# A feed-forward kernel with a 7-product block multiply on 8 NeuronCores: k1 converted by wide GpSimd instructions, two operand sums moved to SBUF, a fifth weight block

## Chip, cores and metric

The kernel runs on all 8 NeuronCores of one Trainium2 chip. Each core takes 2 of the 16 batch entries (2 x 256 = 512 rows) and does the whole network for them; the cores don't talk to each other. The metric is the device time in microseconds (us) of the slowest core.

## What is computed

x is (16, 256, 256) float32, k0, k1, k2 are arrays of booleans, each standing for a weight of +1 or -1. Cut to what matters:

```python
scale = 1.0 / np.sqrt(256)
ys = cond * scale
d = rsqrt(einsum('bi,io->bo', ys * ys, weight * weight) + 1e-8)
h = einsum('bsi,io->bso', x * ys[:, None, :], weight) * d[:, None, :]

h = concatenate([h, -h], axis=-1)             # 256 -> 512
h = relu(s0 * (h @ pm1(k0))) * 2              # pm1(k) = where(k, 1.0, -1.0); k0 is 512 x 1024
h = relu(s1 * (h @ pm1(k1))) * 2              # k1 is 1024 x 1024
h = s2 * (h @ pm1(k2))                        # k2 is 1024 x 256
return x + h
```

## The kernel before, in words

The program is written out by hand for each engine (no scheduler): each engine runs its own list in order, and semaphores join the lists. 128 features lie on the partitions and the 512 rows of the core on the free axis (256 of batch entry 0, then 256 of entry 1). Every float32 operand is fed to TensorE in two parts, "hi" (rounded to the matmul's format) and "lo" (the rest), so each product is done twice with the same weights.

Stages: a modulated projection (lines 505 to 515), the first layer into PSUM banks 0 to 7 (lines 525 to 560; one bank holds one tile of 128 features by 512 rows), the middle layer, and the last layer in three pieces (loop over PIECES at the end of the tensor block).

The middle layer (k1, 1024 x 1024) is done as a 2 x 2 block multiply with seven products instead of eight. The input features are cut in halves 1 and 2 (4 tiles each), the rows in the two batch entries. The seven products run in the order p1, p2, p5, p6, p7, p3, p4 (`product`, lines 562 to 588). A product is 4 output tiles (m = 0..3) of 8 matmuls each (4 hi, 4 lo), in two pairs p = 0, 1; a pair fills one PSUM bank. Banks: Z (0, 1), W (2, 3), Y (4, 5), C22 (6, 7). p1 goes to Z, p2 to W, p5 to Y; p6 and p7 are added onto what Z holds, p3 onto Y, and p4 onto Z.

- Right operands (L261 makes hi on ScalarE, L384 makes lo on VectorE): b11, b21, b22 are relu'd first-layer tiles; t1 = b12 - b11 (L390), t3 = b22 - b12 (L395), t2 = t3 + b11 (L400), t4 = t2 - b21 (L406). T1 to T4 are written over the first-layer sums in PSUM; t3, t2 and t4 of pair 0 one after another in banks 4 and 5, those of pair 1 in banks 6 and 7. ScalarE keeps copies of relu'd tiles in SBUF: b1_kept (L277), b21_kept (L269).
- Left operands (weights): k1_sb holds k1 as uint8. GpSimd makes p1's block_a (L214), p2's block_b (L216) as k - 0.5, then p6's block_d = block_c - block_a (L220), p3's block_b = block_b - block_d (L225, in place, once p2 is done), p4's block_c (L229, once p5 is done), and the last layer's weights (L233). VectorE makes p5's block_c from two k1 blocks (function `s1`, L412, two instructions of 1024 elements between the operand sums) and p7's block_a as a difference of two k1 blocks (L461, four instructions after the C11 sums).
- PSUM holds running sums that must be copied before more is added to them: ScalarE (`keep`, L272) copies p1 (p1_kept), p5 (p5_kept) and p1 + p6 (p16_kept). p6 waits for p1_copied, p7 for p16_copied, p3 for p5_copied, each by pair. VectorE combines: C11 (L453) from W and p1_kept, then C22 (L467), C12 (L473), C21 (L478), and after each ScalarE makes its hi (L306, L315, L318, L321) and VectorE its lo (L446).
- ScalarE's list after the operands is fixed: p1_kept of pair 1, hi of t4 pair 1, hi of C11 pair 0 and 1 (L306, each waits for VectorE's L453), p5_kept twice, p16_kept twice (all L272), then C22 and so on.
- p5 writes bank 4, which holds t3, t2 and t4 of pair 0. So before p5 TensorE waits until t4 of pair 0 has its hi and lo (`free_of_t("t4", 1)`).

Of the kernel before, what the change touches and what calls it, by code (L numbers as in the profile page):

```python
# [51 lines left out]
def build(nc, small, x00, x01, x10, x11, k00, k01, k1, k2, out):  # L52
# [5 lines left out]
    with ctx:  # L58
# [265 lines left out]
        def _(dve):  # L324
# [84 lines left out]
            def s1(p):  # L409

                dve.wait_ge(k1_in[HB // 2 + p], 16)
                dve.scalar_tensor_tensor(wt1["p5"][:, pair(p)], k1_sb[:, HB + 2 * p:HB + 2 * p + 2, 0:HB], -1.0,  # L412
                                         k1_sb[:, HB + 2 * p:HB + 2 * p + 2, HB:KH],
                                         ALU.add, ALU.add).then_inc(wt1_made["p5"], 1)
# [219 lines left out]
```

## Time and profile before

| | us |
|---|---|
| median of 3 runs | 61.13 (61.01 to 64.97) |
| the profiled execution, its own time | 61.26 |
| span of its slowest core (core 7) | 59.5 |
| spans of the 8 cores | 57.8 to 59.5 |
| TensorE busy in that span | 53.0 |
| VectorE, GpSimd, ScalarE busy | 39.4, 29.5, 23.7 |

The span runs from the first to the last instruction of a core; some 1.8 us of the run's own time lie around it. In the rows below, PE is TensorE's matmul, PEld its weight load, DVE VectorE, ACT ScalarE, POOL GpSimd. "L384" is line 384 of the kernel. A row of a timeline is: start in us from the span's start, length in us, engine, line, operation, output<-inputs, shapes, count, and in brackets the idle time ahead of it and what ended it. Back-to-back instructions of one engine overlap a little in these records, so the distance between two starts says more than one length. A row of a view by stretch is: the stretch, its length, then busy time and count of instructions of PE, PEld, DVE, ACT and POOL, the granted clock of TensorE (1.00 is 2.4 GHz), the DMA share and GB/s. A row of instructions by line and shape ends in busy us, mean ns of one | idle us before them. Helpers record many operations on one line: L384 is the lo part of all of b11, b21, b22 and t1 to t4.

### The profile page before, as it was taken

To read this page: it belongs to the slowest core of one execution; us is meant where nothing else is said; L and a number is where in the kernel's file an instruction comes from. 1 tells how busy PE (TensorE), PEld (TensorE's weight loads), DVE (VectorE), ACT (ScalarE), POOL (GpSimd) and SP (SyncE) were. 2 spreads that over 40 slices of the span, in tenths; PEclk is the share of its full clock that TensorE was granted. 3 is DMA by queue.
4 is the path that set the end of the run, shared out by engine and by line. 5 is a ranking of instruction groups with operands and counts; after the bars stand their busy time and mean duration, and the time that the engine had idled before them with its cause. 6 is when DMAs were issued, how large, how long until landed. Compare 5 with 4: busy or idle time off the path is not lost.

```text
span 59.5 us, 973 instructions; the slowest of 8 cores (57.8 to 59.5 us)
## 1 busy us (share of the span) xinstructions
PE 53.0 (89%) x368; PEld 49.7 (84%) x368; DVE 39.4 (66%) x71; ACT 23.7 (40%) x42; POOL 29.5 (50%) x30
## 2 busy tenths in 40 slices
PE   4989999999999987780899999999999999999920
PEld 5968989988899976660999999999999998889900
DVE  0025459968799999999955779945685587632230
ACT  5422256098999406255444294404304434000000
POOL 1015000029999999999999999997000000000000
PEclk9999999999999999999955899999999999999999
DMA  0687989920000000000000000000000000001412
GB/s 0 105 275 117 265 278 321 322 94 0 0 0 0 0 0 0 0 0 0 6 0 0 0 11 0 0 0 0 0 0 0 0 0 0 11 0 62 159 43 88
DMA packets 2292, 3.21 MB, mean 54 GB/s; under 512 B 240, under 2 KB 1392, under 8 KB 2288
## 3 DMA queue, kind: packets, MB, share of 16 engines
q1 hardware_dynamic: 2288, 3.15, 17.9%
q8 instruction: 3, 0.05, 0.3%
q14 instruction: 1, 0.01, 0.1%
HBM read 2.63 MB, written 0.52 MB: 53 GB/s over the span
## 4 chain that ended last, share of the span: by engine, by line
PE 64%; DVE 16%; issue 6%; DMA 6%; ACT 4%; DVEq 0%
PE psum L574 35%; PE psum L551 16%; PE psum L505 6%; DMA small_sb<-in_small_dram 6%; DVE b_lo L384 6%; DVE block_c L412 3%; PE psum L539 3%; DVE t_lo L384 3%; PE psum L513 3%; ACT b_kept L277 2%; DVE psum L395 1%; DVE psum L406 1%; PE psum L501 1%; ACT t_hi L261 1%; DVE psum L390 1%
## 5 line engine op out<-in xcount | busy, mean ns | idle before, releaser
L214 POOL TENSOR_SCALAR block_a<-k_sb 128x512 fp32r<-128x512 uint8 x4 | 5.9, 1499 | 7.5 <-DVE wt L360 7.5
L446 DVE SCALAR_TENSOR_TENSOR h_lo<-psum,h_hi 128x512 fp32r<-128x512 f32 x8 | 5.5, 691 | 4.1 <-ACT h_hi L306 1.3
L551 PE MATMUL psum<-h_hi,wt 128*128 128x512 f32 (+1 forms) x36 | 8.0, 343 | 0.0
L551 PE MATMUL psum<-h_lo,wt 128*128 128x512 f32 (+1 forms) x36 | 7.9, 342 | 0.0
L574 PE MATMUL psum<-t_hi,block_c 128*128 128x256 f32 x32 | 6.0, 318 | 1.9 <-issue 1.9
L261 ACT ACTIVATE t_hi<-psum 128x512 fp32r<-128x512 f32 x8 | 4.8, 599 | 6.5 <-DVE psum L400 3.2
L574 PEld LDWEIGHTS psum<-t_hi,block_c 128*128 128x128 f32 x32 | 5.2, 226 | 2.1 <-issue 2.1
L551 PEld LDWEIGHTS psum<-h_lo,wt 128*128 128x128 f32 x36 | 5.8, 190 | 0.8
L216 POOL TENSOR_SCALAR block_b<-k_sb 128x512 fp32r<-128x512 uint8 x4 | 6.4, 1626 | 0.0
L551 PEld LDWEIGHTS psum<-h_hi,wt 128*128 128x128 f32 x36 | 5.8, 190 | 0.7
L574 PE MATMUL psum<-b_hi,block_b 128*128 128x256 f32 x32 | 5.4, 291 | 0.9 <-POOL block_b L216 0.9
L574 PE MATMUL psum<-t_lo,block_c 128*128 128x256 f32 x32 | 6.0, 316 | 0.0
L384 DVE SCALAR_TENSOR_TENSOR t_lo<-psum,t_hi 128x512 fp32r<-128x512 f32 x8 | 5.5, 683 | 0.7 <-ACT t_hi L261 0.7
L574 PEld LDWEIGHTS psum<-b_hi,block_b 128*128 128x128 f32 x32 | 4.4, 191 | 1.5 <-POOL block_b L216 0.9
L574 PEld LDWEIGHTS psum<-t_lo,block_c 128*128 128x128 f32 x32 | 5.2, 226 | 0.0
L574 PE MATMUL psum<-b_lo,block_b 128*128 128x256 f32 x32 | 5.1, 282 | 0.0
L225 POOL TENSOR_TENSOR block_b<-block_b,block_d 128x512 fp32r<-128x512 f32 x4 | 5.0, 1282 | 0.1
L220 POOL TENSOR_TENSOR block_d<-block_c,block_a 128x512 fp32r<-128x512 f32 x4 | 5.0, 1272 | 0.0
L384 DVE SCALAR_TENSOR_TENSOR b_lo<-psum,b_hi 128x512 fp32r<-128x512 f32 x6 | 4.1, 687 | 1.1 <-ACT b_kept L277 1.1
L272 ACT ACTIVATE p_kept<-psum,sign 128x512 f32<-128x512 f32 x6 | 4.0, 686 | 1.5 <-PE psum L574 1.5
L574 PEld LDWEIGHTS psum<-b_lo,block_b 128*128 128x128 f32 x32 | 4.4, 192 | 0.0
L492 DVE SCALAR_TENSOR_TENSOR y_sb<-psum,small_sb,x_sb 128x256 f32<-128x256 f32 (+1 forms) x3 | 1.7, 573 | 4.0 <-PE psum L551 4.0
(67 smaller groups left out, 99.1 us busy)
## 6 DMA issues: line engine op xcount, KB each, us to landing
k_sb<-in_k_dram SPq DMA_DIRECT2D x5, 256.0 KB, 6.8
x_sb<-in_x_dram SPq DMA_DIRECT2D x4, 128.0 KB, 4.3
k_sb<-in_k_dram SPq DMA_DIRECT2D x1, 384.0 KB, 5.7
small_sb<-in_small_dram SPq DMA_DIRECT2D x1, 259.5 KB, 3.3
out_dram<-y_sb SPq DMA_DIRECT2D x1, 256.0 KB, 2.2
out_dram<-y_sb SPq DMA_DIRECT2D x2, 128.0 KB, 1.7
k_sb<-in_k_dram SPq DMA_DIRECT2D x1, 128.0 KB, 5.1
```

The costliest lines, as they stand in the source:

```text
L214: pool.tensor_scalar(wt1["p1"][:, m], k1_block(0, 0, m), -0.5, None, ALU.add).then_inc(wt1_made["p1"], 1)
L216: pool.tensor_scalar(wt1["p2"][:, m], k1_block(0, 1, m), -0.5, None, ALU.add).then_inc(wt1_made["p2"], 1)
L220: pool.tensor_tensor(wt1["p6"][:, m], wt1["p5"][:, m].bitcast(fp32), wt1["p1"][:, m].bitcast(fp32), ALU.subtract).then_inc(wt1_made["p6"], 1)
L225: pool.tensor_tensor(wt1["p3"][:, m], wt1["p2"][:, m].bitcast(fp32), wt1["p6"][:, m].bitcast(fp32), ALU.subtract).then_inc(wt1_made["p3"], 1)
L261: act.activation(h1[name][0][:, pair(p)], sums, ACT.Relu if name[0] == "b" else ACT.Copy).then_inc(h1_high[name], 1)
L272: act.activation(kept[:, pair(p)], tiles_of(first, p), ACT.Copy, scale=sign1[:]).then_inc(copied, 1)
L384: dve.scalar_tensor_tensor(h1[name][1][:, pair(p)], sums, 0.0, h1[name][0][:, pair(p)].bitcast(fp32), ALU.max if name[0] == "b" else ALU.a ...
L412: dve.scalar_tensor_tensor(wt1["p5"][:, pair(p)], k1_sb[:, HB + 2 * p:HB + 2 * p + 2, 0:HB], -1.0, k1_sb[:, HB + 2 * p:HB + 2 * p + 2, HB:KH],
L446: dve.scalar_tensor_tensor(h2[1][tiles], sums, 0.0, h2[0][tiles].bitcast(fp32), ALU.max, ALU.subtract).then_inc(h2_split, 1)
L505: return pe.matmul(proj_bank(b, m), w_mod[:, b, kt, m * P:(m + 1) * P], x_sb[:, b, kt], start=(kt == 0), stop=(kt == KD - 1))
L551: mm = pe.matmul(sums, weights[kt], h[part][:, kt, a:z], start=(part == 0 and kt == 0), stop=(part == 1 and kt == kts - 1))
L574: mm = pe.matmul(sums, weights[:, m, kt], h[part][:, kt], start=(fresh and m % 2 == 0 and part == 0 and kt == 0), stop=(m % 2 == 1 and par ...
```

## The change

1. GpSimd makes p1's and p2's weights by two instructions each of 1024 elements per partition, with two operations (times 1.0, minus 0.5), where there were four of 512 with one operation. p4's weights are two instructions of 1024 instead of four of 512.
2. GpSimd makes p5's weights too: one TENSOR_SCALAR of 2048 elements (k - 1), then four TENSOR_TENSOR additions of 512. VectorE's `s1` (two instructions of 1024) is gone.
3. T2 and T4 of pair 0 are written to a new SBUF tile t24 and read from there. p5 now waits for t2 of pair 0 to be made instead of t4's hi and lo.
4. p7's weights (k11 - k21) go to a fifth block, block_e, and VectorE makes them (`s3`) between the last operand parts, ahead of C11. Before, they went to block_a after C11.
5. ScalarE's and VectorE's lists of the t operands are in another order: t3 of both pairs first, then t2, then t4. p1_kept of pair 1 comes after hi of t4 pair 1.
6. y_sb lies over b21_kept, to make room.

```diff
-        block_a, block_b, block_c, block_d = (sb(f"block_{i}", [P, HB, HB, P], fp32r) for i in "abcd")
+        block_a, block_b, block_c, block_d, block_e = (sb(f"block_{i}", [P, HB, HB, P], fp32r) for i in "abcde")
...
-               "p7": block_a, "p3": block_b, "p4": block_c}
+               "p7": block_e, "p3": block_b, "p4": block_c}
...
+        t24 = sb("t24", [P, 2, SEQ])
...
-        y_sb = sb("y_sb", [P, KD, ROWS])
+        y_sb = b21_kept[:].rearrange("p (m t) s -> p m (t s)", m=KD)
...
+        def t24_of(p):
+            return h1_sums(1, 1, 1) if p else t24[:]
...
-            for m in range(HB):
-                pool.tensor_scalar(wt1["p1"][:, m], k1_block(0, 0, m), -0.5, None, ALU.add).then_inc(wt1_made["p1"], 1)
+            for i, name in enumerate(("p1", "p2")):
+                for p in range(PAIRS):
+                    pool.wait_ge(k1_in[p], 16)
+                    pool.tensor_scalar(wt1[name][:, pair(p)], k1_sb[:, pair(p), HB * i:HB * (i + 1)], 1.0, -0.5,
+                                       ALU.mult, ALU.add).then_inc(wt1_made[name], 1)
+            for i in range(K1_LOADS // 2, K1_LOADS):
+                pool.wait_ge(k1_in[i], 16)
+            pool.tensor_scalar(wt1["p5"][:], k1_sb[:, HB:KH, HB:KH], 1.0, -1.0, ALU.mult, ALU.add).then_inc(k22_less_1, 1)
+            pool.wait_ge(k22_less_1, 1)
             for m in range(HB):
-                pool.tensor_scalar(wt1["p2"][:, m], k1_block(0, 1, m), -0.5, None, ALU.add).then_inc(wt1_made["p2"], 1)
-            pool.wait_ge(wt1_made["p1"], HB)
+                pool.tensor_tensor(wt1["p5"][:, m], k1_sb[:, HB + m, 0:HB], wt1["p5"][:, m].bitcast(fp32),
+                                   ALU.add).then_inc(wt1_made["p5"], 1)
+            pool.wait_ge(wt1_made["p1"], PAIRS)
             for m in range(HB):
-                pool.wait_ge(wt1_made["p5"], m // 2 + 1)
+                pool.wait_ge(wt1_made["p5"], m + 1)
...
             high_of_t("t3", 0, h1_sums(1, 0, 1))
-            high_of_t("t2", 0, h1_sums(1, 0, 1))
+            high_of_t("t3", 1, h1_sums(1, 1, 1))
+            high_of_t("t2", 0, t24_of(0))
             act.wait_ge(sign_made, 1)
             act.wait_ge(product_done["p1"], 1)
             keep(p1_kept, Z, 0, p1_copied)
-            high_of_t("t3", 1, h1_sums(1, 1, 1))
-            high_of_t("t4", 0, h1_sums(1, 0, 1))
             high_of_t("t2", 1, h1_sums(1, 1, 1))
+            high_of_t("t4", 0, t24_of(0))
+            high_of_t("t4", 1, h1_sums(1, 1, 1))
             act.wait_ge(product_done["p1"], 2)
             keep(p1_kept, Z, 1, p1_copied)
-            high_of_t("t4", 1, h1_sums(1, 1, 1))
...
             def t2(p):
+
                 dve.wait_ge(h1_split["t3"], p + 1)
-                dve.tensor_tensor(h1_sums(1, p, 1), h1_sums(1, p, 1), b1_kept[:, pair(p), cols(0)],
+                dve.tensor_tensor(t24_of(p), h1_sums(1, p, 1), b1_kept[:, pair(p), cols(0)],
                                   ALU.add).then_inc(t_made["t2"], 1)
...
-                dve.tensor_tensor(h1_sums(1, p, 1), h1_sums(1, p, 1), b21_kept[:, pair(p)],
+                dve.tensor_tensor(t24_of(p), t24_of(p), b21_kept[:, pair(p)],
                                   ALU.subtract).then_inc(t_made["t4"], 1)
...
+            def s3(m):
+                dve.wait_ge(k1_in[(HB + m) // (KH // K1_LOADS)], 16)
+                dve.tensor_tensor(wt1["p7"][:, m], k1_sb[:, m, 0:HB], k1_sb[:, HB + m, 0:HB],
+                                  ALU.subtract).then_inc(wt1_made["p7"], 1)
...
             t3(0)
-            s1(0)
             low_of("b21", 1, h1_sums(1, 1, 0))
+            low_of("b22", 1, h1_sums(1, 1, 1))
+            t3(1)
             low_of("t3", 0, h1_sums(1, 0, 1))
             t2(0)
-            s1(1)
-            low_of("b22", 1, h1_sums(1, 1, 1))
-            t3(1)
-            low_of("t2", 0, h1_sums(1, 0, 1))
-            t4(0)
             low_of("t3", 1, h1_sums(1, 1, 1))
             t2(1)
-            low_of("t4", 0, h1_sums(1, 0, 1))
+            low_of("t2", 0, t24_of(0))
+            t4(0)
             low_of("t2", 1, h1_sums(1, 1, 1))
             t4(1)
+            s3(0)
+            low_of("t4", 0, t24_of(0))
+            s3(1)
             low_of("t4", 1, h1_sums(1, 1, 1))
+            s3(2)
+            s3(3)
...
-            dve.wait_ge(product_done["p1"], PAIRS)
-            dve.wait_ge(wt1_made["p6"], HB)
-            for i in range(K1_LOADS):
-                dve.wait_ge(k1_in[i], 16)
-            for m in range(HB):
-                dve.tensor_tensor(wt1["p7"][:, m], k1_sb[:, m, 0:HB], k1_sb[:, HB + m, 0:HB],
-                                  ALU.subtract).then_inc(wt1_made["p7"], 1)
...
-            product("p5", Y, True, lambda p: free_of_t("t4", 1))
+            product("p5", Y, True, lambda p: pe.wait_ge(t_made["t2"], 1))
```

VectorE, from t2 of pair 0 to the second C11 sum, before (t_lo and b_lo are the lo parts, block_c p5's weights, the line with p_kept is C11):

```order
L400 TENSOR_TENSOR psum<-psum,b_kept 128x2x256
L412 SCALAR_TENSOR_TENSOR block_c<-k_sb 128x1024
L384 SCALAR_TENSOR_TENSOR b_lo<-psum,b_hi 128x512
L395 SCALAR_TENSOR_TENSOR psum<-psum,b_kept 128x2x256
L384 SCALAR_TENSOR_TENSOR t_lo<-psum,t_hi 128x512
L406 TENSOR_TENSOR psum<-psum,b_kept 128x2x256
L384 SCALAR_TENSOR_TENSOR t_lo<-psum,t_hi 128x512
L400 TENSOR_TENSOR psum<-psum,b_kept 128x2x256
L384 SCALAR_TENSOR_TENSOR t_lo<-psum,t_hi 128x512 x2
L406 TENSOR_TENSOR psum<-psum,b_kept 128x2x256
L384 SCALAR_TENSOR_TENSOR t_lo<-psum,t_hi 128x512
L453 SCALAR_TENSOR_TENSOR psum<-psum,sign,p_kept 128x512
```

The same stretch in the changed kernel, from the lo part of t2 of pair 0 on (t is the tile t24, block_e holds p7's weights, its line 392 is the old 384, 415 the old 406, 462 the old 453):

```order
L392 SCALAR_TENSOR_TENSOR t_lo<-t,t_hi 128x512
L415 TENSOR_TENSOR t<-t,b_kept 128x512
L392 SCALAR_TENSOR_TENSOR t_lo<-psum,t_hi 128x512
L415 TENSOR_TENSOR psum<-psum,b_kept 128x2x256
L420 TENSOR_TENSOR block_e<-k_sb 128x512
L392 SCALAR_TENSOR_TENSOR t_lo<-t,t_hi 128x512
L420 TENSOR_TENSOR block_e<-k_sb 128x512
L392 SCALAR_TENSOR_TENSOR t_lo<-psum,t_hi 128x512
L420 TENSOR_TENSOR block_e<-k_sb 128x512 x2
L462 SCALAR_TENSOR_TENSOR psum<-psum,sign,p_kept 128x512
```

The four block_e instructions have moved ahead of the first C11 sum (before, they stood behind the second), and seven of the instructions ahead of it now take both inputs from SBUF: the two that read t with t_hi, the one that reads t with b_kept, and the four on k_sb.

GpSimd's list from p1's weights to the end, before:

```order
L214 TENSOR_SCALAR block_a<-k_sb 128x512 x4
L216 TENSOR_SCALAR block_b<-k_sb 128x512 x4
L220 TENSOR_TENSOR block_d<-block_c,block_a 128x512 x4
L225 TENSOR_TENSOR block_b<-block_b,block_d 128x512 x4
L229 TENSOR_SCALAR block_c<-k_sb 128x512 x4
L233 TENSOR_SCALAR wt<-k_sb 128x2048
```

And in the changed kernel:

```order
L216 TENSOR_SCALAR block_a<-k_sb 128x1024 x2
L216 TENSOR_SCALAR block_b<-k_sb 128x1024 x2
L220 TENSOR_SCALAR block_c<-k_sb 128x2048
L223 TENSOR_TENSOR block_c<-k_sb,block_c 128x512 x4
L228 TENSOR_TENSOR block_d<-block_c,block_a 128x512 x4
L233 TENSOR_TENSOR block_b<-block_b,block_d 128x512 x4
L237 TENSOR_SCALAR block_c<-k_sb 128x1024 x2
L241 TENSOR_SCALAR wt<-k_sb 128x2048
```

Where eight narrow TENSOR_SCALAR stood there are five wide ones, and four TENSOR_TENSOR for p5's weights have come in, so twelve of that kind now stand in a row.

## Rows read from the trace of the kernel before

**Rows 1.** The page: busy time of TensorE, granted clock in 40 slices of the span.

```profile
PE 53.0 (89%) x368; PEld 49.7 (84%) x368; DVE 39.4 (66%) x71; ACT 23.7 (40%) x42; POOL 29.5 (50%) x30
PEclk9999999999999999999955899999999999999999
```

**Rows 2.** The chain of work that ended last, its end (start us, us, what).

```profile
28.42 20.90 PE psum L574 x160
...
56.85 0.48 DVE y_sb L492
```

**Rows 3.** Timeline of TensorE, from p2's first tile to p7's first matmul.

```profile
20.89 0.64 PE L574 MATMUL psum<-b_hi,block_b 128*128 128x256 f32 x4
...
25.86 0.64 PE L574 MATMUL psum<-b_lo,block_b 128*128 128x256 f32 x4
28.42 0.71 PE L574 MATMUL psum<-t_hi,block_c 128*128 128x256 f32 x4 [1.92 <-issue]
...
33.81 0.64 PE L574 MATMUL psum<-t_hi,block_d 128*128 128x256 f32 x4
...
37.64 0.28 PE L574 MATMUL psum<-t_hi,block_a 128*128 128x256 f32 x1
```

**Rows 4.** Busy time and granted clock by stretch, cores 7 and 2, around the idle of TensorE.

```profile
26.50:28.40 1.90, 0.00 (x1) 0.01 (x1) 1.79 (x4) 1.18 (x3) 1.90 (x2) 1.00 0.00 0
29.90:33.30 3.40, 3.40 (x18) 3.40 (x18) 2.15 (x4) 1.15 (x2) 3.26 (x4) 0.51 0.00 0
...
28.05:31.90 3.85, 3.85 (x32) 3.85 (x33) 2.72 (x4) 1.51 (x3) 3.71 (x4) 1.00 0.01 2
```

**Rows 5.** Instructions by line and shape: GpSimd's on the weights.

```profile
L214 POOL TENSOR_SCALAR block_a<-k_sb 128x512 fp32r<-128x512 uint8 x4 | 5.9, 1499 | 7.5 <-DVE wt L360 7.5
L220 POOL TENSOR_TENSOR block_d<-block_c,block_a 128x512 fp32r<-128x512 f32 x4 | 5.0, 1272 | 0.0
L229 POOL TENSOR_SCALAR block_c<-k_sb 128x512 fp32r<-128x512 uint8 x4 | 4.1, 1048 | 0.0
L233 POOL TENSOR_SCALAR wt<-k_sb 128x2048 fp32r<-128x2048 uint8 x1 | 1.9, 1896 | 0.0
```

**Rows 6.** Timeline of VectorE, the operand parts: starts that follow each other.

```profile
18.42 0.68 DVE L384 SCALAR_TENSOR_TENSOR b_lo<-psum,b_hi 128x512 fp32r<-128x512 f32 x1
19.02 0.69 DVE L395 SCALAR_TENSOR_TENSOR psum<-psum,b_kept 128x512 f32<-128x512 f32 x1
...
26.32 0.68 DVE L384 SCALAR_TENSOR_TENSOR t_lo<-psum,t_hi 128x512 fp32r<-128x512 f32 x1
27.03 0.70 DVE L400 TENSOR_TENSOR psum<-psum,b_kept 128x512 f32<-128x512 f32 x1
```

**Rows 7.** Timeline of VectorE and ScalarE, from the first C11 sum to p16_kept.

```profile
31.09 0.75 DVE L453 SCALAR_TENSOR_TENSOR psum<-psum,sign,p_kept 128x512 f32<-128x512 f32 x1
...
34.39 1.26 ACT L272 ACTIVATE p_kept<-psum,sign 128x512 f32<-128x512 f32 x2
35.92 0.69 ACT L272 ACTIVATE p_kept<-psum,sign 128x512 f32<-128x512 f32 x1 [0.27 <-PE psum L574]
```

**Rows 8.** Timelines of core 7, then core 6: GpSimd's last L225 and VectorE's first L461.

```profile
34.05 1.29 POOL L225 TENSOR_TENSOR block_b<-block_b,block_d 128x512 fp32r<-128x512 f32 x1
35.14 0.75 DVE L461 TENSOR_TENSOR block_a<-k_sb 128x512 fp32r<-128x512 uint8 x1
...
33.99 1.30 POOL L225 TENSOR_TENSOR block_b<-block_b,block_d 128x512 fp32r<-128x512 f32 x1
35.01 0.82 DVE L461 TENSOR_TENSOR block_a<-k_sb 128x512 fp32r<-128x512 uint8 x1
```

**Rows 9.** Single lines, core 7: duration ns min/median/max, first and last start us.

```profile
L461 DVE TENSOR_TENSOR block_a<-k_sb x4: 753/1092/1092, 35.1 to 37.8; 128x512 fp32r<-128x512 uint8 x4
L412 DVE SCALAR_TENSOR_TENSOR block_c<-k_sb x2: 1215/1215/1215, 19.6 to 22.7; 128x1024 fp32r<-128x1024 uint8 x2
L216 POOL TENSOR_SCALAR block_b<-k_sb x4: 1483/1560/1903, 18.8 to 23.6; 128x512 fp32r<-128x512 uint8 x4
```

More of the change, by code:

```diff
@@ L163, in build @@
         p1_copied, p16_copied, p5_copied = sem("p1_copied"), sem("p16_copied"), sem("p5_copied")
+        k22_less_1 = sem("k22_less_1")
         c11_made, c12_made, c21_made, c22_made = (sem(f"c{i}_made") for i in (11, 12, 21, 22))
@@ L204, in _ @@
             pool.tensor_tensor(gain[:], s01[:], sign1[:], ALU.mult).then_inc(gain_steps, 1)
-            def k1_block(i, j, m):
-                pool.wait_ge(k1_in[(HB * i + m) // (KH // K1_LOADS)], 16)
-                return k1_sb[:, HB * i + m, HB * j:HB * (j + 1)]
             pool.wait_ge(wt0_made, KH)
+            for i, name in enumerate(("p1", "p2")):
[7 more added lines that the diff above has]
+            pool.wait_ge(k22_less_1, 1)
             for m in range(HB):
-                pool.tensor_scalar(wt1["p1"][:, m], k1_block(0, 0, m), -0.5, None, ALU.add).then_inc(wt1_made["p1"], 1)
+                pool.tensor_tensor(wt1["p5"][:, m], k1_sb[:, HB + m, 0:HB], wt1["p5"][:, m].bitcast(fp32),
+                                   ALU.add).then_inc(wt1_made["p5"], 1)
+            pool.wait_ge(wt1_made["p1"], PAIRS)
             for m in range(HB):
-                pool.tensor_scalar(wt1["p2"][:, m], k1_block(0, 1, m), -0.5, None, ALU.add).then_inc(wt1_made["p2"], 1)
-            pool.wait_ge(wt1_made["p1"], HB)
-            for m in range(HB):
-                pool.wait_ge(wt1_made["p5"], m // 2 + 1)
+                pool.wait_ge(wt1_made["p5"], m + 1)
                 pool.tensor_tensor(wt1["p6"][:, m], wt1["p5"][:, m].bitcast(fp32), wt1["p1"][:, m].bitcast(fp32),
@@ L227, in _ @@
             pool.wait_ge(product_done["p5"], PAIRS)
-            for m in range(HB):
-                pool.tensor_scalar(wt1["p4"][:, m], k1_block(1, 1, m), -1.0, 0.5,
+            for p in range(PAIRS):
+                pool.tensor_scalar(wt1["p4"][:, pair(p)], k1_sb[:, HB + 2 * p:HB + 2 * p + 2, HB:KH], -1.0, 0.5,
                                    ALU.mult, ALU.add).then_inc(wt1_made["p4"], 1)
@@ L405, in t4 @@
                 dve.wait_ge(b21_copied, p + 1)
-                dve.tensor_tensor(h1_sums(1, p, 1), h1_sums(1, p, 1), b21_kept[:, pair(p)],
+                dve.tensor_tensor(t24_of(p), t24_of(p), b21_kept[:, pair(p)],
                                   ALU.subtract).then_inc(t_made["t4"], 1)
[L409 to L414, printed above, removed]
+            def s3(m):
+                dve.wait_ge(k1_in[(HB + m) // (KH // K1_LOADS)], 16)
+                dve.tensor_tensor(wt1["p7"][:, m], k1_sb[:, m, 0:HB], k1_sb[:, HB + m, 0:HB],
+                                  ALU.subtract).then_inc(wt1_made["p7"], 1)
             low_of("b11", 0, h1_sums(0, 0, 0))
@@ L455, in _ @@
                 h2_split_of(p, 0, 0, p, tiles_of(W, p))
-            dve.wait_ge(product_done["p1"], PAIRS)
-            dve.wait_ge(wt1_made["p6"], HB)
-            for i in range(K1_LOADS):
-                dve.wait_ge(k1_in[i], 16)
-            for m in range(HB):
-                dve.tensor_tensor(wt1["p7"][:, m], k1_sb[:, m, 0:HB], k1_sb[:, HB + m, 0:HB],
-                                  ALU.subtract).then_inc(wt1_made["p7"], 1)
             dve.wait_ge(h1_high["t4"], PAIRS)
@@ L566, in product @@
                         ready(p)
-                    pe.wait_ge(wt1_made[name], m // 2 + 1 if name == "p5" else m + 1)
+                    pe.wait_ge(wt1_made[name], p + 1 if name in ("p1", "p2", "p4") else m + 1)
                     sums = tiles_of(first, p)[:, m % 2]
```

## The prediction, made before the changed kernel was run

> **What bounds the kernel now.** I read first the page, then the chain of waits from its end, then TensorE's timeline, then the lists of the engines that TensorE waits for. The page shows TensorE busy for 53.0 of 59.5 us, and in the forty slices its granted clock falls to about a half in three of them, near the middle [rows 1]. The chain ends in one unbroken run of middle-layer matmuls from 28.42 on, then the last layer, then the last y at 56.85 + 0.48 = 57.33 [rows 2]. So the end is set by TensorE, and what can be gained lies before 28.42, or in the slow clock. The timeline shows both [rows 3]. A product at full clock takes 3.83 us (p6 from 33.81 to 37.64). p2 starts at 20.89 and could be over at 24.72. It is over at 26.50, since it waits for GpSimd's block_b, and then p5 starts only at 28.42, when the hi and lo parts of t4 of pair 0 have freed bank 4. That is 3.70 us lost. p5 then takes 33.81 - 28.42 = 5.39 us instead of 3.83: after the idle time from 26.5 to 28.4 the granted clock was 0.51 from 29.9 to 33.3, while core 2, after the same wait, ran on at 1.00 [rows 4]. That is 1.56 us more on the slowest core. The change aims at 3.70 + 1.56 = 5.26 us.
>
> **The change part by part.**
>
> *GpSimd's conversions.* A one-operation conversion of 512 elements takes 1.50 us, a two-operation one of the same size 1.05, and one of 2048 elements 1.90 [rows 5]. One of 1024 isn't there: half of the 2048 is 0.95, twice the 512 is 2.10. I take 1.05, near the lower end, because the 512s ran beside VectorE's L461 and both were stretched (below). The last L216 starts at 23.6 and is over at 25.2 [rows 9]; going back by 6.4 and 5.9 us GpSimd's work on k1 starts at 12.9. New: four of 1.05 bring p1's and p2's weights by 17.1 (p2 needs its last at 20.89 + 2.9 = 23.8, so its waits go), the 2048 one 19.0, and four sums of 1.27 (L220's price; with an uint8 input no row shows one, the nearest are 1.05 and 1.50) 24.1. p5 takes them from 24.7 on. With the upper ends (2.10, 1.50) the last comes at 29.2 and p5's last tile would be 1.6 us late. p6's weights follow, 5.1 us, to 29.2, and p6 wants the first at 28.4, the last at 31.3. Hidden, with some 2 us to spare.
>
> *t24.* p5 now waits for t2 of pair 0. On VectorE starts follow each other at 0.60 to 0.61 us, and at 0.71 where an instruction waits for the one ahead of it [rows 6]. From t3 of pair 0 at 19.02 four steps of 0.61 and one of 0.71 bring t2's start to 22.2, its end to 22.9. So p5 starts at 24.72, as soon as p2 is over, and without idle time the clock has no cause to fall: p6 can be over at 24.72 + 2 x 3.83 = 32.4, where p7 started at 37.64. If nothing else were late, 5.2 us would be won.
>
> *What is late next.* p7 adds onto banks that hold p1 + p6, so it waits for p16_kept of pair 0. That copy stands on ScalarE behind hi of both C11 pairs, which wait for VectorE's two C11 sums, and behind both p5_kept. From the first C11 sum (31.09) to the end of the p5 copies (34.39 + 1.26 = 35.65) it is 4.56 us, and the copy itself takes 0.69; before, only 0.27 us of idle time stood between, for TensorE [rows 7]. None of this gets shorter. So p7 can start 5.25 us after C11 starts. And C11 now stands behind the four p7 weight instructions (`s3`). From 19.02 to C11 there are 18 steps, four of 0.71 and fourteen of 0.605 at the best: 11.3 us, so C11 at 30.3, p7 at 35.6. This alone cuts the gain from 5.2 to 2.0 us.
>
> *Two inputs from SBUF.* Seven of those instructions read both inputs from SBUF: lo of t2, t4 itself and lo of t4 (pair 0), and four `s3`. Beside them GpSimd now runs twelve TENSOR_TENSOR in a row, 15 us from 19.0 on, so all seven meet them. What happens then is to be read at one place [rows 8]. On core 7 the first L461 starts 0.20 us ahead of the end of GpSimd's L225 and takes 0.75; on core 6 it starts 0.28 ahead and takes 0.82. A start 0.08 earlier costs 0.07 more: VectorE waits until about 0.13 us before GpSimd's instruction ends. The later three L461, beside L229, take 1.09 each [rows 9]: the engines take turns. Carried on to the whole of a sum of 1.27, a full wait is 1.27 - 0.13 = 1.1 us, and after each turn GpSimd, which has waited, goes first. Four of the seven directly follow another of them (t4, lo of t4, `s3` 1 and 3): 4 x 1.1 = 4.4. `s3` 2 follows one PSUM instruction (0.6): 0.5. lo of t2 and `s3` 0 come at any point of a sum: 0.6 each. Sum 6.1 us. The bounds are 0 and 7 x 1.1 = 7.7; I take 6.1, as the only rows of this pair of operations follow the end of GpSimd's instruction so closely. C11 then starts at 36.4 and p7 at 41.7, 4.1 us later than before. GpSimd is held back too, by some 0.5 us per turn, three of them within p6's weights: done at some 30.8, still ahead of p6's last tile.
>
> The SBUF page of the Trainium skill ("SBUF — State Buffer", Who interferes with whom) says that a VectorE instruction with two SBUF inputs and a GpSimd instruction that reads SBUF exclude each other, for the whole instruction, by who starts first. The L461 rows agree. One row disagrees: L412, with two SBUF inputs, starts at 19.6, in the middle of the first L216 (from 18.8, at least 1.48 long), and takes the 1215 ns that its twin takes [rows 9]; only a L216 became long (1.90). By the rule the sum is the one above, and if all GpSimd instructions behaved as L216 did, the 6.1 us would be nothing.
>
> *The clock.* TensorE is idle from 32.4 to 41.7. An idle time of 1.9 us brought one stretch of 3.4 us at 0.51 on core 7, none on core 2 [rows 4]; with a longer one I expect such a stretch behind it on the slowest core again: 1.56 us, between 0 and twice this.
>
> *The rest.* p7's weights are ready before C11, so before p7. p3's weights are done near 37, p4's near 39, and TensorE wants them after 45. y_sb over b21_kept: its last reader is t4 of pair 1, 25 us ahead of the first y. All nothing.
>
> *Sum*, against the profiled execution (61.26 us, 57.33 of it to the last y): p7 4.1 us later, plus 1.56 for the clock, as p7 to the end is one run of TensorE: + 5.7, 66.9 us. The median of the runs shown is 61.13, 0.13 less, which I leave aside.
>
> **Rivals.**
>
> *A. Short waits.* Each of the seven costs only what L461 lost beside L229, 1.09 - 0.75 = 0.34: 2.4 us. C11 at 32.7, p7 at 38.0, 0.3 late, plus 1.56: 63.1. For it: it is the measured price of most L461. Against it: L229 is a shorter instruction than the sums.
>
> *B. No waits, the clock falls.* C11 at 30.3, p7 2.0 us earlier, but 32.4 to 35.6 is still an idle time of 3.2 us, longer than the one that cost 1.56: 61.26 - 2.0 + 1.56 = 60.8, no difference to be measured. For it: L412.
>
> *C. Faster.* As B, but the slowest core keeps its clock, as core 2 did: 61.26 - 2.0 = 59.3. It decides where the seven waits together stay below 0.8 us. Against it: the idle time is longer than core 2's, and there are eight cores of which the slowest counts.
>
> That the change removes the wait ahead of p5 seems sure; that this reaches the end is what the forecast denies.
>
> **How the numbers follow.** Full turns, 66.9: 0.56. Rival A: 0.19. Rival B: 0.16. Rival C: 0.09. The likeliest case's own range: with the waits between 4.4 and 7.7 us and the clock between 1 and 1.6 it is 64.6 to 68.5. The range takes in A and B: 60.8 to 68.5; it leaves out C and a little at the top. A measurement of this kernel tells about 2% (1.2 us) from no change. Slower by more: forecast and A, 0.75. Within: B, 0.16. Faster: C, 0.09.
>
> **What would show it.** Right: p5 starts within 0.1 us of p2's end, near 24.7, on all cores; conversions of 1024 near 1.05; lo of t2, t4, lo of t4 and `s3` last 1.2 to 1.8 us each where alone they take 0.68; C11 starts at 36 to 37; TensorE idles some 9 us ahead of p7, waiting for p16_kept, and p5 runs at 1.00 while a stretch near 0.5 follows the idle time. Wrong: the seven take 0.7 us, C11 starts near 30.5 and p7 near 35.6 (B or C, told apart by the granted clock after the idle time); or p7 starts at 32.4, which would mean that I misread ScalarE's list.

## The result, and the profile after

The changed kernel takes 68.5 us (median of 4 runs, 67.68 to 69.14) where the kernel before took 61.18 (4 runs, 61.01 to 64.97). Some executions of either kernel fall into a slower state, in which single cores take longer, so all ratios here compare the fast ones alone: 67.7 to 68.1 us against 61.0 to 61.2, 1.111 times as long, 95% interval 1.105 to 1.118. Forecast were 66.9 us, range 60.8 to 68.5. The median lies at the upper end of the range; the profiled execution, which the sum stands against, took 68.06.

The page of core 7, the slowest: busy time, and two of the rows in 40 slices.

```profile
span 66.3 us, 966 instructions; the slowest of 8 cores (64.2 to 66.3 us)
...
PE 53.8 (81%) x368; PEld 51.3 (77%) x368; DVE 41.9 (63%) x69; ACT 23.6 (36%) x42; POOL 28.4 (43%) x29
...
PE   5999999999999999999700000799999999999930
...
PEclk9999999999999999999999755555699999999999
```

TensorE now works without a gap up to the middle and then stands idle for five slices (of 1.66 us). Its clock falls in the third of them, while it is idle, and stays at a half into the work behind them. Before, TensorE was idle for one slice, and the slow clock, three slices, came behind it [rows 1]:

```profile
PE   4989999999999987780899999999999999999920
```

The timeline of TensorE, in the places of [rows 3]:

```profile
24.35 0.64 PE L576 MATMUL psum<-b_lo,block_b 128*128 128x256 f32 x4
24.83 0.64 PE L576 MATMUL psum<-t_hi,block_c 128*128 128x256 f32 x4
...
28.67 0.64 PE L576 MATMUL psum<-t_hi,block_d 128*128 128x256 f32 x4
...
41.75 1.22 PE L576 MATMUL psum<-t_hi,block_e 128*128 128x256 f32 x4 [9.09 <-ACT p_kept L280]
...
48.29 0.64 PE L576 MATMUL psum<-b_hi,block_b 128*128 128x256 f32 x4
```

p5 starts at 24.83 right behind p2, p6 at 28.67: 5.1 us ahead of before. Then p7 waits 9.1 us for p_kept, here p16_kept, and starts at 41.75, 4.1 us later than before. It takes 6.54 us, not 3.83. By stretch, from the end of p6, the granted clock (the third number from the end) is:

```profile
32.60:36.00 3.40, 0.07 (x1) 0.00 (x0) 3.40 (x4) 0.00 (x0) 3.40 (x3) 1.00 0.00 0
...
39.00:41.70 2.70, 0.00 (x0) 0.00 (x0) 1.02 (x2) 2.33 (x5) 1.42 (x1) 0.50 0.00 0
41.75:47.60 5.85, 5.85 (x27) 5.85 (x28) 1.30 (x2) 1.13 (x2) 0.00 (x0) 0.50 0.00 0
```

VectorE's timeline from the lo part of t2 of pair 0 to the first C11 sum (t is the SBUF tile t24):

```profile
24.16 1.09 DVE L392 SCALAR_TENSOR_TENSOR t_lo<-t,t_hi 128x512 fp32r<-128x512 f32 x1
25.28 1.67 DVE L415 TENSOR_TENSOR t<-t,b_kept 128x512 f32<-128x512 f32 x1
26.87 0.68 DVE L392 SCALAR_TENSOR_TENSOR t_lo<-psum,t_hi 128x512 fp32r<-128x512 f32 x1
27.59 0.70 DVE L415 TENSOR_TENSOR psum<-psum,b_kept 128x512 f32<-128x512 f32 x1
28.20 1.71 DVE L420 TENSOR_TENSOR block_e<-k_sb 128x512 fp32r<-128x512 uint8 x1
29.83 1.77 DVE L392 SCALAR_TENSOR_TENSOR t_lo<-t,t_hi 128x512 fp32r<-128x512 f32 x1
31.53 1.77 DVE L420 TENSOR_TENSOR block_e<-k_sb 128x512 fp32r<-128x512 uint8 x1
33.23 0.68 DVE L392 SCALAR_TENSOR_TENSOR t_lo<-psum,t_hi 128x512 fp32r<-128x512 f32 x1
33.83 2.81 DVE L420 TENSOR_TENSOR block_e<-k_sb 128x512 fp32r<-128x512 uint8 x2
36.57 0.75 DVE L462 SCALAR_TENSOR_TENSOR psum<-psum,sign,p_kept 128x512 f32<-128x512 f32 x1
...
L420 DVE TENSOR_TENSOR block_e<-k_sb x4: 1146/1728/1775, 28.2 to 34.9; 128x512 fp32r<-128x512 uint8 x4
```

The last line, the four `s3` by themselves, splits the row at 33.83: the last one starts at 34.9, so `s3` 2 takes 1.15 us and `s3` 3 about 1.7.

Read the lengths by inputs. The same operation on line 392 takes 0.68 us with one input in PSUM and 1.09 or 1.77 with both in SBUF; on line 415 it is 0.70 against 1.67. No row has an idle time in brackets: the wait is inside the instruction, and VectorE counts as busy. Where one such instruction directly follows another (t4, lo of t4, `s3` 1 and 3), it takes 1.67 to 1.77.

GpSimd's timeline over the same stretch, and its instructions by single line (ns min/median/max):

```profile
19.12 4.34 POOL L223 TENSOR_TENSOR block_c<-k_sb,block_c 128x512 fp32r<-128x512 uint8 x4
23.39 5.97 POOL L228 TENSOR_TENSOR block_d<-block_c,block_a 128x512 fp32r<-128x512 f32 x4
29.50 6.59 POOL L233 TENSOR_TENSOR block_b<-block_b,block_d 128x512 fp32r<-128x512 f32 x4
```

```profile
L216 POOL TENSOR_SCALAR block_a<-k_sb x2: 1049/1050/1052, 13.1 to 14.1; 128x1024 fp32r<-128x1024 uint8 x2
L223 POOL TENSOR_TENSOR block_c<-k_sb,block_c x4: 1111/1124/1132, 19.1 to 22.3; 128x512 fp32r<-128x512 uint8 x4
L233 POOL TENSOR_TENSOR block_b<-block_b,block_d x4: 1552/1710/1732, 29.5 to 34.4; 128x512 fp32r<-128x512 f32 x4
```

The wide conversion takes the 1.05 us that were forecast, the sum with an uint8 input 1.12 (I had taken 1.27). GpSimd is held back too: the four sums for p6 take 5.97 us and those for p3 6.59, where before they took 5.0 [rows 5] and 5.1 (L225, 1.28 each).

The parts add up. The last y is over at 64.13, before at 57.33: 6.80 us later. p7 starts 4.11 later and takes 2.71 longer: 6.82.

### The profile page after: what moved, and what is told of

It reads as the page before. It is cut to its first block, busy times and chain, and to the rows that moved or that the text cites. A ratio compares the mean times of both kernels' runs of the same rounds, so it can differ in the third digit from the quotient of the medians.

```text
span 66.3 us, 966 instructions; the slowest of 8 cores (64.2 to 66.3 us)
## 1 busy us (share of the span) xinstructions
PE 53.8 (81%) x368; PEld 51.3 (77%) x368; DVE 41.9 (63%) x69; ACT 23.6 (36%) x42; POOL 28.4 (43%) x29
## 3 DMA queue, kind: packets, MB, share of 16 engines
HBM read 2.63 MB, written 0.52 MB: 48 GB/s over the span
## 4 chain that ended last, share of the span: by engine, by line
PE 53%; DVE 29%; issue 7%; ACT 7%; DVEq 0%
PE psum L576 22%; PE psum L553 14%; DVE t_lo L392 9%; DVE block_e L420 8%; PE psum L507 6%; DVE b_lo L392 5%; PE psum L500 5%; PE psum L541 3%; PE psum L515 3%; ACT p_kept L280 3%; DVE psum L462 2%; ACT h_hi L314 2%; ACT b_kept L285 1%; DVE psum L403 1%; DVE psum L415 1%
## 5 line engine op out<-in xcount | busy, mean ns | idle before, releaser
L576 PE MATMUL psum<-t_hi,block_e 128*128 128x256 f32 x16 | 4.3, 415 | 9.1 <-ACT p_kept L280 9.1
L576 PEld LDWEIGHTS psum<-t_hi,block_e 128*128 128x128 f32 x16 | 3.8, 325 | 9.3 <-ACT p_kept L280 9.3
L233 POOL TENSOR_TENSOR block_b<-block_b,block_d 128x512 fp32r<-128x512 f32 x4 | 6.6, 1676 | 0.1
L420 DVE TENSOR_TENSOR block_e<-k_sb 128x512 fp32r<-128x512 uint8 x4 | 6.3, 1594 | 0.0
L228 POOL TENSOR_TENSOR block_d<-block_c,block_a 128x512 fp32r<-128x512 f32 x4 | 6.0, 1528 | 0.0
L216 POOL TENSOR_SCALAR block_a<-k_sb 128x1024 fp32r<-128x1024 uint8 x2 | 2.1, 1050 | 8.2 <-DVE wt L368 8.2
L576 PE MATMUL psum<-t_hi,block_c 128*128 128x256 f32 x32 | 5.1, 283 | 0.0
L469 DVE SCALAR_TENSOR_TENSOR psum<-psum,sign,p_kept 128x512 f32<-128x512 f32 x2 | 1.5, 758 | 5.7 <-PE psum L576 5.7
L269 ACT ACTIVATE t_hi<-psum 128x512 fp32r<-128x512 f32 x6 | 3.6, 599 | 2.6 <-DVE psum L403 1.7
L314 ACT ACTIVATE h_hi<-psum 128x512 fp32r<-128x512 f32 x2 | 1.2, 598 | 9.3 <-DVE psum L462 9.3
```

The costliest lines, as they stand in the source:

```text
L216: pool.tensor_scalar(wt1[name][:, pair(p)], k1_sb[:, pair(p), HB * i:HB * (i + 1)], 1.0, -0.5, ALU.mult, ALU.add).then_inc(wt1_made[name], 1)
L233: pool.tensor_tensor(wt1["p3"][:, m], wt1["p2"][:, m].bitcast(fp32), wt1["p6"][:, m].bitcast(fp32), ALU.subtract).then_inc(wt1_made["p3"], 1)
L269: act.activation(h1[name][0][:, pair(p)], sums, ACT.Relu if name[0] == "b" else ACT.Copy).then_inc(h1_high[name], 1)
L314: act.activation(h2_tiles(0, 0, p), tiles_of(W, p), ACT.Relu).then_inc(h2_high, 1)
L420: dve.tensor_tensor(wt1["p7"][:, m], k1_sb[:, m, 0:HB], k1_sb[:, HB + m, 0:HB], ALU.subtract).then_inc(wt1_made["p7"], 1)
L576: mm = pe.matmul(sums, weights[:, m, kt], h[part][:, kt], start=(fresh and m % 2 == 0 and part == 0 and kt == 0), stop=(m % 2 == 1 and par ...
```

## Experiments

The theory: a VectorE instruction with both inputs in SBUF and a GpSimd instruction that reads SBUF exclude each other, so each of the seven waits out a GpSimd sum; this delays C11, ScalarE's copies behind it, and p7. The times of VectorE's starts below come from the slowest core of each profile. Within one profile they differ by up to 1.4 us from core to core (C11 of the changed kernel: 35.20 to 36.57), but the slowest cores of e1 to e8 and v1 start p2 at 20.8 to 21.6, so across these profiles they are good to some 0.8 us. Each experiment ran beside the kernel before, whose median was 61.66 us beside e1, e2, e3 and e5, 61.33 beside e4, e6, e7 and v1, 61.95 beside e5b, v2 and v3, and 61.15, once, beside e8; the changed kernel did not run again beside them.

**GpSimd's sums moved away** (e1_gate_p3).

```diff
             pool.wait_ge(product_done["p2"], PAIRS)
+            pool.wait_ge(wt1_made["p7"], HB)
```

> The changed kernel, but GpSimd's four sums for p3 start only when all of p7's weights are made (TensorE wants p3's weights after 45 us, so this costs nothing there). VectorE's list is untouched. Theory of turns (a VectorE instruction with two SBUF inputs and a GpSimd instruction that reads SBUF exclude each other for the instruction's length): lo of t4 pair 0, s3 1, 2 and 3 have no GpSimd work beside them and fall from 1.77, 1.77, 1.6 and 1.15 us to 0.68 each; those beside p6's sums (lo of t2, t4, s3 0) stay at 1.1 to 1.7. C11 starts 3.7 us earlier, at 32.8, p7 near 38.0, time 68.5 - 3.7 = 64.8, and up to 1 less if the slow clock is shorter. Rival 1 (such instructions are slow by themselves, whoever runs beside): all stay at 1.7, time 68.5. Rival 2 (the wait is for ScalarE or TensorE and only falls together with GpSimd's): as rival 1.

Measured: 64.30 us, 1.044 of the kernel before. VectorE's timeline, from `s3` 0 on, and GpSimd's sums for p3:

```profile
28.16 1.72 DVE L421 TENSOR_TENSOR block_e<-k_sb 128x512 fp32r<-128x512 uint8 x1
29.80 0.68 DVE L393 SCALAR_TENSOR_TENSOR t_lo<-t,t_hi 128x512 fp32r<-128x512 f32 x1
30.41 0.68 DVE L421 TENSOR_TENSOR block_e<-k_sb 128x512 fp32r<-128x512 uint8 x1
31.01 0.68 DVE L393 SCALAR_TENSOR_TENSOR t_lo<-psum,t_hi 128x512 fp32r<-128x512 f32 x1
31.61 1.28 DVE L421 TENSOR_TENSOR block_e<-k_sb 128x512 fp32r<-128x512 uint8 x2
32.81 0.74 DVE L463 SCALAR_TENSOR_TENSOR psum<-psum,sign,p_kept 128x512 f32<-128x512 f32 x1
...
33.02 4.93 POOL L234 TENSOR_TENSOR block_b<-block_b,block_d 128x512 fp32r<-128x512 f32 x4 [3.69 <-DVE block_e L421]
```

Nothing of VectorE's own list was touched, and four instructions fell to 0.68, those that no longer had GpSimd beside them. `s3` 0, beside p6's last sum, still takes 1.72. C11 at 32.8 is the forecast to the tenth. (The expectation has the lengths of `s3` 2 and 3 the wrong way round, see above; their sum is right.) Rivals 1 and 2 are out.

**The tile in PSUM** (e2_t24_psum).

```diff
-            return h1_sums(1, 1, 1) if p else t24[:]
+            return h1_sums(1, 1, 1) if p else tiles_of(Y, 1)
...
-            product("p5", Y, True, lambda p: pe.wait_ge(t_made["t2"], 1))
+            product("p5", Y, True, lambda p: free_of_t("t4", 1) if p else pe.wait_ge(t_made["t2"], 1))
```

> The changed kernel, but T2 and T4 of pair 0 lie in PSUM bank 5 instead of SBUF (p5's second pair, which writes that bank, waits for t4's hi and lo). Theory of turns: the three instructions on the SBUF tile (1.09, 1.67, 1.77 us) fall to 0.68 to 0.70 each, and s3 1 no longer follows another two-input instruction, which saves some 0.5: C11 2.5 to 3.2 us earlier, 33.4 to 34.1, time 65.3 to 66.0. The four s3 stay at 1.1 to 1.7. Rival 1 (a read of PSUM costs what a read of SBUF does; the place of the tile doesn't matter, the seven are slow since GpSimd slows all of VectorE): no change, 68.5. If the bank's wait mattered, p5 would end 2 us later, which p7's own wait hides.

Measured: 64.28 us, 1.044 of the kernel before. All operand parts take 0.68 to 0.70; the `s3` still wait:

```profile
26.57 0.94 DVE L420 TENSOR_TENSOR block_e<-k_sb 128x512 fp32r<-128x512 uint8 x1
27.44 0.68 DVE L392 SCALAR_TENSOR_TENSOR t_lo<-psum,t_hi 128x512 fp32r<-128x512 f32 x1
28.04 1.16 DVE L420 TENSOR_TENSOR block_e<-k_sb 128x512 fp32r<-128x512 uint8 x1
...
29.72 2.88 DVE L420 TENSOR_TENSOR block_e<-k_sb 128x512 fp32r<-128x512 uint8 x2
32.52 0.75 DVE L462 SCALAR_TENSOR_TENSOR psum<-psum,sign,p_kept 128x512 f32<-128x512 f32 x1
```

The place of the tile matters, as the theory says: beside GpSimd's sums, instructions with one input in PSUM keep their 0.68 us. C11 came 0.9 us earlier than the early end of what I expected (and the time 1.0 less): the `s3` that don't follow each other met the end of a sum (0.94, 1.16) more often than I had counted.

**Half as long, twice as many** (e3_half_sums).

```diff
-                pool.tensor_tensor(wt1["p3"][:, m], ...)
+                for k in range(2):
+                    last = pool.tensor_tensor(wt1["p3"][:, m, pair(k)], ...)
+                last.then_inc(wt1_made["p3"], 1)
```

(and the same for p6's sums.)

> The changed kernel, but each of GpSimd's eight sums for p6 and p3 is made as two instructions of 256 elements. Same work, same bytes, same order. Theory of turns: a turn of GpSimd lasts half as long, 0.6 to 0.7 us, a full wait some 0.55 instead of 1.1; VectorE's two-input instructions directly behind one another fall from 1.77 to 1.2 to 1.3 us, C11 comes 2 to 3.5 us earlier, time 65.0 to 66.5. Rival (the two engines share a port's bandwidth, each slowed by the other's bytes): the bytes are the same, so VectorE's instructions stay near 1.7 and the time at 68.5 or above, since GpSimd issues more instructions.

Measured: 64.43 us, 1.046 of the kernel before, C11 at 33.2. A GpSimd sum of 256 elements takes 0.72 us, and VectorE's instructions that directly follow another:

```profile
28.52 1.23 DVE L396 SCALAR_TENSOR_TENSOR t_lo<-t,t_hi 128x512 fp32r<-128x512 f32 x1
29.68 1.22 DVE L424 TENSOR_TENSOR block_e<-k_sb 128x512 fp32r<-128x512 uint8 x1
```

The bytes are the same, the wait fell from 1.1 to 0.55. So with these sums the engines take turns by instruction; they don't share bandwidth. The time came out 0.6 below my interval.

**What holds the turn** (e8_one_op_beside). p3's true weights are left out here.

```diff
-                pool.tensor_tensor(wt1["p3"][:, m], wt1["p2"][:, m].bitcast(fp32), wt1["p6"][:, m].bitcast(fp32),
-                                   ALU.subtract).then_inc(wt1_made["p3"], 1)
+                pool.tensor_scalar(wt1["p3"][:, m], k1_sb[:, m, HB:KH], -0.5, None, ALU.add).then_inc(wt1_made["p3"], 1)
```

> The changed kernel, but GpSimd's four sums for p3 are replaced by four one-operation conversions of 512 elements, the form of the kernel before; p3's true weights are left out. GpSimd works in the same stretch, 1.5 us per instruction. If every GpSimd instruction that reads SBUF keeps VectorE's two-input instructions out for its whole length, lo of t4 pair 0 and s3 1 to 3 take up to 2.0 us each and C11 starts at 37 to 38. If this form leaves them room, as L412 beside L216 suggested in the kernel before, they take 0.68 to 0.8 us each and C11 starts near 32.8, as where GpSimd's work was moved away.

Measured: 65.48 us, a single run. VectorE and GpSimd (L233, now the slow conversion):

```profile
30.63 1.09 DVE L391 SCALAR_TENSOR_TENSOR t_lo<-t,t_hi 128x512 fp32r<-128x512 f32 x1
31.65 0.68 DVE L419 TENSOR_TENSOR block_e<-k_sb 128x512 fp32r<-128x512 uint8 x1
...
32.85 1.28 DVE L419 TENSOR_TENSOR block_e<-k_sb 128x512 fp32r<-128x512 uint8 x2
34.05 0.75 DVE L461 SCALAR_TENSOR_TENSOR psum<-psum,sign,p_kept 128x512 f32<-128x512 f32 x1
...
30.32 6.61 POOL L233 TENSOR_SCALAR block_b<-k_sb 128x512 fp32r<-128x512 uint8 x4 [0.16 <-POOL block_d L228]
```

GpSimd is busy throughout, yet three of the four that count take 0.68 us; lo of t4 waited 0.41. All eight cores show the same. C11 starts at 34.05, not near 32.8: this core starts p2 0.6 us later than the changed kernel's slowest, lo of t2 waited 0.2 longer, and the rest is the 0.41. So this form does leave room, as L412 had shown in [rows 9], and taking turns is shown for GpSimd's TENSOR_TENSOR, not for every instruction of it that reads SBUF. Why the form matters isn't settled by these runs.

**The order alone** (e4_s3_behind_c11): `s3` 0 to 3 back behind the C11 sums.

```diff
-            s3(0)
             low_of("t4", 0, t24_of(0))
-            s3(1)
             low_of("t4", 1, h1_sums(1, 1, 1))
-            s3(2)
-            s3(3)
...
                 h2_split_of(p, 0, 0, p, tiles_of(W, p))
+            for m in range(HB):
+                s3(m)
```

> The changed kernel, but the four s3 (p7's weights) stand behind C11 and its lo parts again, as before the change. Theory: C11 no longer waits for them, only for lo of t2, t4 and lo of t4, which still take turns with GpSimd: C11 at 30.5, p16_kept of pair 0 at 35.8, s3 from 34.6 on beside GpSimd's last sums and conversions, 1.1 to 1.7 us each, so p7's tiles are paced by them, the last weights near 39. p7 starts near 36 and is over near 41: time 61.5 to 63. Rival (the turns cost nothing by themselves, it is the order alone): C11 at 28.8, time 59 to 60.

Measured: 61.58 us, 1.008 of the kernel before (1.004 to 1.013), C11 at 30.41. So most of the 7 us is the price of four weight instructions ahead of C11: in the changed kernel they take 6.1 us from start to start, some 2.4 of it their own length and the rest waits. The gain that is left goes to the waits of the t operands and to the clock: on the slowest core p7 starts at 35.60 after 2.9 us of idle time, and p3 at 42.12, again 6.5 us later; on the other seven p7 takes 6.0 to 6.1 us, waits for its weights included.

**The clock** (e5_filler, e5b_filler_short), 140 and 124 small matmuls between p6 and p7:

```diff
+            pe.wait_ge(h1_high["t4"], PAIRS)
+            pe.wait_ge(h1_split["t4"], PAIRS)
+            for i in range(124):
+                pe.matmul(bank[C22][:, 0:P], idle, idle, start=True, stop=True)
             product("p7", Z, False, lambda p: pe.wait_ge(p16_copied, p + 1))
```

> The changed kernel, with 140 small matmuls on constants (128x128, bf16, into a PSUM bank that is free then) between p6 and p7, issued once t4's lo parts are made (33.9 us); their sums are not used. They last 0.056 us each at full clock, 7.8 us in all, so up to 41.7, when p7 can start. Theory for the clock: it fell because TensorE was idle from 32.5 to 41.7; kept busy, p7 runs at 1.00 and takes 3.83 us instead of 6.54: time 68.5 - 2.7 = 65.8. If the clock has fallen before 33.9 or the filler runs at half speed, it ends up to 4 us late and the time is no better. Rival (the low clock of p7 comes from what all cores draw, or from p7's place in the program): p7 takes 6.5 us all the same, 68.5 or more. C11 stays at 36.6.

> As e5_filler with 124 matmuls instead of 140, so that they are over before p7 can start. C11 stays at 36.6 from the start of the first layer's offset, p7 starts when p16_kept is there, near 41.8, and takes 3.9 us at a clock of 1.00 instead of 6.5: time 68.1 - 2.7 = 65.4. Rival for the clock: p7 takes 6.5 us.

Measured: with 140 the runs scatter from 66.08 to 70.51 us and give no comparison; the filler lasts 8.4 us, and p7 follows it without a wait, so it ends later than p16_kept. With 124: 65.71 us, 1.074 of the kernel before (1.061 to 1.088). TensorE's timeline on its slowest core:

```profile
34.43 7.46 PE L594 MATMUL psum<-const-bfloat16-1.0 128*128 128x128 bf16 x124 [1.30 <-DVE t_lo L392]
42.13 0.74 PE L576 MATMUL psum<-t_hi,block_e 128*128 128x256 f32 x4 [0.24 <-ACT p_kept L280]
...
46.06 0.64 PE L576 MATMUL psum<-b_hi,block_b 128*128 128x256 f32 x4
```

p7 takes 3.93 us, on the other cores too, and starts no earlier than in the changed kernel (41.0 to 42.1). The slow clock came from the idle time, and cost 2.6 us on the slowest core.

**The conversions alone** (e6_wide_only, e7_two_op_narrow), on the kernel before. e6 is part 1 of the change for p1 and p2; e7 keeps eight instructions and changes the form:

```diff
-k1_block(0, 0, m), -0.5, None, ALU.add)
+k1_block(0, 0, m), 1.0, -0.5, ALU.mult, ALU.add)
```

> The kernel before with one part of the change: p1's and p2's weights by two instructions of 1024 elements with two operations each. Theory: p2's waits for block_b go and it is over near 24.7 instead of 26.5, but p5 still waits for t4's hi and lo of pair 0, which VectorE's list sets: p5 at 28.4 or up to 0.2 earlier, time 61.2, the idle time of TensorE only longer (3.7 us); if the longer idle time makes the low clock longer, up to 1.1 us more. Rival (the weights were the bound): p5 starts 1.8 us earlier, time 59.4.

> The kernel before with p1's and p2's weights still in eight instructions of 512 elements, but each with two operations (times 1.0, minus 0.5) instead of one. It measures the form by itself. Theory: the two-operation form alone is the faster one, 0.6 us each where VectorE takes no turn (0.14 + 512 x 0.86 ns from the 1.05 us for 1024 and 1.90 for 2048), and the 1.05 us of p4's conversions before was half waiting for VectorE's L461. Rival (the width makes it): 1.0 to 1.5 us each. Time as e6, 61.2.

Measured: 62.99 us (e6) and 63.03 (e7, a single run), with the kernel before at 61.33 beside them: slower, not equal. e7's conversions take 618 ns each, so the two-operation form makes nearly all of it and the width little (2.37 us for four narrow ones, 2.07 for two wide ones). And GpSimd, done early, now runs p6's first sums beside VectorE's second L412 (e6: GpSimd, then VectorE; L413 is the old 412):

```profile
22.28 1.30 POOL L221 TENSOR_TENSOR block_d<-block_c,block_a 128x512 fp32r<-128x512 f32 x1
22.72 1.94 DVE L413 SCALAR_TENSOR_TENSOR block_c<-k_sb 128x1024 fp32r<-128x1024 uint8 x1
29.20 1.20 PE L575 MATMUL psum<-t_hi,block_c 128*128 128x256 f32 x4 [4.26 <-issue]
```

L413 takes 0.73 us more than the 1.21 us of its twin: the sum ends at 23.58, and 23.58 - 0.13 - 22.72 = 0.73, the same 0.13 as in [rows 8]. On the slowest cores p5 starts at 29.20 instead of 28.42 and takes 6.54 us instead of 5.39. I had expected it at 28.4 or earlier, and up to 1.1 us more from the clock: the first missed by 0.8 us, the second came to 1.15.

**A version of its own** (v1_all). On the changed kernel: the tile in PSUM (e2's edit), GpSimd's p3 sums behind p7's weights (e1's), and VectorE's list like this:

```diff
             low_of("t2", 1, h1_sums(1, 1, 1))
+            low_of("t4", 0, t24_of(0))
             t4(1)
-            s3(0)
-            low_of("t4", 0, t24_of(0))
-            s3(1)
             low_of("t4", 1, h1_sums(1, 1, 1))
-            s3(2)
-            s3(3)
...
                                          ALU.mult, ALU.add).then_inc(c11_made, 1)
-                h2_split_of(p, 0, 0, p, tiles_of(W, p))
+            s3(0)
+            h2_split_of(0, 0, 0, 0, tiles_of(W, 0))
+            s3(1)
+            h2_split_of(1, 0, 0, 1, tiles_of(W, 1))
+            s3(2)
+            s3(3)
```

> A version against both kernels, on the changed one: T2/T4 of pair 0 in PSUM bank 5, both C11 sums right behind the operand parts, the four s3 in VectorE's gaps behind them, and GpSimd's p3 sums only after p7's weights. Theory of turns: nothing but s3 0 (beside p6's last sum) takes a turn; C11 at 27.9, p16_kept of pair 0 near 32.1, p7 at 32.5 right behind p6, its last weights by 33.5. TensorE runs without a gap of over 0.5 us from 10 us to the end and its clock stays at 1.00: 5.2 us less than before, 56 to 57 us. Rival (another wait takes its place, such as p3's weights, which now start at 33): 58 to 60.

Measured: 57.01 us, 0.930 of the kernel before (0.923 to 0.936). C11 starts at 29.07, not at 27.9, in part since the last operand part waited 0.66 us for ScalarE; it was early enough even so. The page's row of the clock, and the end of the chain of waits:

```profile
PEclk9999999999999999999999999999999999999999
```

```profile
17.59 9.59 PE psum L578 x80
27.18 0.12 issue
27.29 17.51 PE psum L578 x144
44.80 7.50 PE psum L555 x48
```

TensorE runs from 9.8 us to the last y with one short gap, in p5, ahead of 27.29.

**Two parts of it undone** (v2_t24_sbuf: the tile in SBUF again; v3_no_gate: without the wait ahead of p3's sums).

> v1 with one part undone: T2 and T4 of pair 0 in the SBUF tile again. Theory of turns: lo of t2, t4 and lo of t4 meet GpSimd's last p5 sum and p6's sums, 1.0 to 1.7 us each instead of 0.7; the C11 sums start 2.0 to 2.8 us later than the 29.1 of v1, near 31.5, and p16_kept of pair 0, which in v1 was ready 0.3 us before p7, now holds p7 up by some 2.3 us; with this idle time the slowest core's clock falls (1.5 us): time 57.0 + 2.3 + 1.5 = 60.8. Rival (only s3's place matters): 57.0.

> v1 with one part undone: GpSimd's p3 sums start as soon as p6's are made (28.7) instead of after p7's weights. Theory of turns: the four s3 (30.4 to 34.1 in v1, 0.68 each) meet them and take 1.2 to 1.8 us; p7's weights of tile 2 and 3 come 0.8 to 1.4 us after TensorE wants them (35.0, 36.0), C11 stays at 29.1: time 57.8 to 58.6. Rival (no turns when the C11 sums are out of the way): 57.0.

Measured: 58.20 us (0.949 of before, 0.938 to 0.959) and 57.65 (0.940, 0.932 to 0.949). The single times are those of core 7. In v2 lo of t2, t4 and lo of t4 take 1.09, 1.67 and 1.00 us, p7 waits 1.65 us (1.65 to 1.67 on all cores), and the clock stays at 1.00 through p7: I had added 1.5 us for it that didn't come, and a wait of 2.3. In v3 the four `s3` take 1.49, 1.18 and 2.63 (two), and p7, whose third and fourth tile wait for their weights, takes 4.73 us instead of 3.84. The signs are as expected, both sizes smaller. v3's interval and v1's overlap, so what the wait ahead of p3's sums is worth in v1 is shown by the timeline rather than by the time.

## Why the prediction came out as it did

In brackets stands what was forecast.

- *p5 freed.* Right: p5 at 24.83 (24.72), p6 at 28.67, and on all eight cores p5 follows p2 without a wait.
- *p7 behind C11 on ScalarE's list.* Right: C11's start to p7 is 41.75 - 36.57 = 5.18 us (5.25), and in e1 to e4, which move C11 by up to 6.2 us, it is 5.18 or 5.19 again.
- *Seven instructions with two SBUF inputs.* Right in kind and size: C11 at 36.57 (36.4), the full wait 1.1 us, shown by e1, e2 and e3. That the sum of the waits, 6.1 us, came out to the tenth is in part luck: lo of t2 waited 0.4 (0.6) and `s3` 0 waited 1.0 (0.6), and these two had been taken as chance points of a sum. The four that follow another waited 1.0 to 1.1 (1.1), `s3` 2 waited 0.5 (0.5). GpSimd was done with p6's weights at 29.4 (30.8): it began them 0.7 us earlier and lost 0.9 us to turns, not 1.5.
- *The clock.* This is the term that was mis-sized. I took 1.56 us, the price of the idle time of 1.9 us on core 7, and measured 2.71. The bounds (0 to twice 1.56) held it, but the 1 to 1.6 in the likeliest case's own range did not. Taking one row's price for an idle time five times as long was the error. Before, the clock was still at 1.00 up to p5's start and fell within p5 [rows 4]; now it had fallen in the idle time, and most of p7 ran at 0.50. On the slowest cores p7 took 6.5 us after 2.9 us of idle time (e4), 5.3 (e1) and 9.1. The eight cores of one profile differ, though: 5.6 to 6.5 us after 9.1, 6.1 to 6.5 in e1, and after 1.9 us, in the kernel before, p5 took 3.9 on three cores and 5.3 to 5.4 on five. So the slowest core shows the upper end of a spread. 61.26, 4.11 for p7's start and 2.71 give 68.08, against 68.06 of the profiled execution.
- *Rivals.* A asked for waits of 0.34 each, B and C for none; the waits were 0.4 to 1.1. C11 at 30.3, which B and C needed, was not reached even in e1, where GpSimd's sums for p3 were out of the way: those for p5 and p6 still met three of the seven.
- What I had not seen at all: that faster conversions alone make the kernel slower (e6, e7). GpSimd's sums then move onto L412, which makes p5 0.8 us late, and behind the longer idle time of 4.3 us p5 takes 1.15 us more on the slowest core.

## What to carry to other kernels

Before two VectorE operands are both put in SBUF, look at what GpSimd does at that time: beside its TENSOR_TENSOR the wait shows as a longer instruction, not as idle time, and it was up to 1.1 us for a sum of 1.27. Leave one operand in PSUM, cut GpSimd's instructions, or move its work to where it has slack. And when a wait ahead of one product goes, follow the list of the engine that the next product needs: here 5 us were won and lost again one product later, until work that nobody waited for was moved out of the way (v1, 7% less than before).
